# Attention sums of an LSTM layer taken per segment inside the recurrent pass

**Profiler page.** How to read it: one execution, slowest core, us unless ns; L and a number is a source line. 1 busy time by engine, 2 the same in 40 slices (tenths; PEclk the granted TensorE clock), 3 DMA queues, 4 the chain that set the end, 5 groups by cost and what they waited for, 6 DMA issues and landing times. The chain is left out here.

```text
span 1729.6 us, 20820 instructions
## 1 busy us (share of the span) xinstructions
PE 1571.7 (91%) x5238; PEld 787.0 (45%) x5238; DVE 1468.2 (85%) x1619; ACT 1026.3 (59%) x2093; POOL 1029.1 (59%) x455
## 2 busy tenths in 40 slices
PE   6999999999999999999999999999967779999963
PEld 2444344444343434444443434344322239999930
DVE  8417999999999999999999999999988965545579
ACT  2245666757575766667575757666676445545543
POOL 4024788787787888887877878878874730000012
PEclk9999999999999999999999999999988989999975
DMA  8976664756666656647566666566302011000002
GB/s 307 352 247 239 226 219 167 268 208 242 228 211 232 211 221 207 247 167 266 200 241 231 212 229 218 214 216 236 122 13 92 0 43 67 0 1 0 0 0 97
DMA packets 52072, 298.30 MB, mean 172 GB/s; under 512 B 5522, under 2 KB 5522, under 8 KB 19092
## 3 DMA queue, kind: packets, MB, share of 16 engines
q1 hardware_dynamic: 49680, 293.30, 47.8%
q10 hardware_dynamic: 2308, 4.20, 0.6%
HBM read 285.68 MB, written 11.80 MB: 172 GB/s over the span
## 5 line engine op out<-in xcount | busy, mean ns | idle before, releaser
L504 PE MATMUL bank<-ring,xh 128*128 128x512 f32 x2048 | 952.9, 593 | 15.5 <-DVE xh L971 15.2
L883 POOL TENSOR_TENSOR work<-work 128x1024 f32<-128x1024 f32 x210 | 516.5, 2460 | 238.9 <-DVE work L1064 232.6
L1103 DVE TENSOR_TENSOR_SCAN work<-bank,hstate,work 128x512 f32<-128x512 f32 x512 | 627.3, 1266 | 2.6 <-ACT bank L749 1.2
L504 PEld LDWEIGHTS bank<-ring,xh 128*128 128x128 f32 x2048 | 388.3, 190 | 458.9 <-issue 423.8
L749 ACT ACTIVATE bank<-work,a_neg 128x512 f32<-128x512 f32 x512 | 345.6, 688 | 303.3 <-DVE work L1103 303.0
L1056 DVE TENSOR_TENSOR work<-work,bank 128x1024 f32<-128x1024 f32 x256 | 309.6, 1214 | 59.9 <-PE bank L441 46.0
L441 PE MATMUL bank<-bc_parts,sel 96*128 96x512 bf16 x512 | 193.2, 386 | 33.9 <-DVE work L1064 25.6
L1064 DVE TENSOR_TENSOR work<-work,bank 128x1024 f32<-128x1024 f32 x182 | 216.2, 1194 | 0.0
L436 PE MATMUL bank<-work,w_sb 128*128 128x512 f32 (+2 forms) x352 | 185.0, 622 | 24.6 <-ACT work L665 11.2
L936 POOL TENSOR_TENSOR ring<-work,ring 128x512 f32 (+1 forms) x16 | 17.7, 1111 | 291.2 <-DVE ring L1214 289.3
L846 POOL TENSOR_TENSOR work<-work 128x1024 f32<-128x1024 f32 x48 | 113.3, 2360 | 79.9 <-ACT work L647 79.7
(11 more groups left out here) (141 smaller groups left out, 1441.9 us busy)
## 6 DMA issues: line engine op xcount, KB each, us to landing
ring<-adj_t SPq DMA_DIRECT2D x256, 1024.0 KB, 4.8
xh<-x_rows SPq DMA_DIRECT2D x16, 256.0 KB, 7.2
work<-x_t SPq DMA_DIRECT2D x16, 256.0 KB, 4.8
x_scratch<-work ACTq DMA_DIRECT2D x16, 256.0 KB, 5.4
work<-x_scratch SPq DMA_DIRECT2D x1, 4096.0 KB, 13.3
out_t<-ring SPq DMA_DIRECT2D x16, 256.0 KB, 2.2
xl_scratch<-work SPq DMA_DIRECT2D x13, 256.0 KB, 2.2
ring<-xl_scratch SPq DMA_DIRECT2D x1, 3328.0 KB, 13.1
```

Source lines behind the costliest of these rows:

```text
L504: last = nc.tensor.matmul(mixed[:, :], xn[:, j, :], a, start=(j == 0), stop=(j == BLK - 1))
L883: nc.gpsimd.tensor_tensor(out=acc, in0=hc[0] if n == 1 else acc, in1=hc[n % 2], op=ALU.add).then_inc(y_added, 1)
L1103: nc.vector.tensor_tensor_scan(hb[s % 2][:, h, :], da[h], dbu[s % 2][:, h, :], hstate[:, HV * s + h:HV * s + h + 1], ALU.mult, ALU.add).th ...
```

**Timings so far.**

| what | value |
|---|---|
| median of three runs | 1729.42 us |
| profiled execution: its own time / its span | 1731.43 us / 1729.6 us |
| mean granted TensorE clock | 0.965 of full speed |
| PE busy | 1571.7 us (91%) |
| DVE busy | 1468.2 us (85%) |
| ACT busy | 1026.3 us (59%) |
| POOL busy | 1029.1 us (59%) |
| DMA | 298.30 MB, mean 172 GB/s |
| first LSTM matmul | about 1422 us |
| last hidden state of the pass written | 1657.95 us |

**Reference program.**

```python
x = x + gnn(layernorm(x), adj, ...)              # adjacency product, then a Mamba block
h = lstm(layernorm(x))                           # 8192 steps, h is [N, 128]
g = argmax(h @ W_lin.T + b_lin, axis=-1)         # 0 or 1 per token
w = g[:, None] * h
inc = cumsum(w, axis=0)                          # over all tokens
prefix = inc - w
suffix = inc[-1:] - inc
x = x + 2.0 * h + prefix * fw_att + suffix * bw_att
```

**Modification.** The warm-up is left as it is but for the order of its out-gate matmuls. In the pass, each step now also does, for all 256 segments at the token just finished: the logits (PE), `2*h` (ACT), `2*h + x1` (POOL), and on DVE the selection `wsel`, a running sum `cum` for each segment, and two updates of `final`. These run also in a pass that turns out not to be the last; there is one pass here. Behind the pass stand one scan over the 256 segment sums, one constant per segment, and one addition per chunk. `x`, the residual and the output are held with the step as the outer index in each chunk; the host permutes them. The 2 x 2 banks of the out gate become two, so that its input matmul moves behind the hidden ones of the same step. The first input matmuls of the pass are issued ahead of the wait for the start states. `psq` and `prs` share their space with `sq` and `rs`.

```diff
-        out_gate = [[bank[4], bank[7]], [bank[5], bank[6]]]
-        l_bank = [bank[5], bank[6]]
+        out_gate = [bank[4], bank[5]]
+        l_bank = [bank[6], bank[7]]
...
-            ops.tensor_tensor(out=dest.rearrange("p (t s) -> p s t", s=SPC), in0=xd.rearrange("p (s t) -> p s t", s=SPC),
-                              in1=prs.rearrange("p (s t) -> p s t", s=SPC), op=ALU.mult).then_inc(xl_ready, 1)
+            ops.tensor_tensor(out=dest, in0=xd, in1=prs, op=ALU.mult).then_inc(xl_ready, 1)
...
-                        nc.gpsimd.tensor_tensor(out=yv, in0=yv, in1=sz[q], op=ALU.mult).then_inc(y_ready, 1)
+                        nc.gpsimd.tensor_tensor(out=by_step(yp), in0=by_token(yv), in1=by_token(sz[q]), op=ALU.mult).then_inc(y_ready, 1)
...
 # TensorE, in the pass
+            def out_part(t, b, alone=False):
+                last = nc.tensor.matmul(out_gate[b][:, 0:HS], W("w_ih", 3 * D, 4 * D), inputs(t, b), start=True, stop=alone)
+                if not alone:
+                    last = nc.tensor.matmul(out_gate[b][:, 0:HS], W("w_hh", 3 * D, 4 * D), hs[:, t, b * HS:(b + 1) * HS],
+                                            start=False, stop=True)
+                last.then_inc(out_gate_ready, 1)
...
+            def logits(u, q, earlier):
+                pe.wait_ge(wsel_ready, earlier + u + 1)
+                nc.tensor.matmul(l_bank[q][:, 0:NSEG], wlin, hs[:, u + 1, :], start=True, stop=True).then_inc(logit_ready, 1)
...
                 for e in range(2):
                     for b in range(2):
                         if not (from_zero and e == 0):
                             hidden_part(t + e, e, b, 0 if first and e == 0 else done + 2 * (t + e) + (b - 1))
+                        if earlier is not None and b == 1 and not (first and e == 0):
+                            logits(t + (e - 1), 1 - e, earlier)
                         if not (last_pair and e == 1):
                             input_part(t + e + 1, 1 - e, b)
...
-            def chunk(i, q):
-                wait(pe, wsel_ready, i - 1)
-                nc.tensor.matmul(l_bank[q][:, :], wlin, hs[:, 1:SEG + 1, bass.ds(i * SPC, SPC)],
-                                 start=True, stop=True).then_inc(logit_ready, 1)
 # ScalarE, after the two halves of a step
+            def double(u, q, earlier):
+                act.wait_ge(a_ready, earlier + u + 1)
+                nc.scalar.activation(h2[q], hs[:, u + 1, :], ACT.Copy, scale=2.0).then_inc(h2_ready, 1)
 # GpSimd
+                        pool.wait_ge(h2_ready, SEG * pn + (t + e + 1))
+                        nc.gpsimd.tensor_tensor(out=final[:, :, cols], in0=by_chunk_seg(h2[e]), in1=x1_all[:, :, cols],
+                                                op=ALU.add).then_inc(a_ready, 1)
 # VectorE
+            def cell_step(t, done, between=None):
+                for b in range(2):
...
+                    nc.vector.tensor_tensor(out=c_st[:, seg], in0=ig_fc[b][:, 0:HS], in1=ig_fc[b][:, HS:2 * HS],
+                                            op=ALU.add).then_inc(cell_ready, 1)
+                    if between is not None:
+                        between[2 * b]()
+                    dve.wait_ge(tc_ready, done + b + 1)
+                    nc.vector.tensor_tensor(out=hs[:, t + 1, seg], in0=sg[b][:, 2 * HS:3 * HS], in1=tc[b],
+                                            op=ALU.mult).then_inc(hid_ready, 1)
+                    if between is not None:
+                        between[2 * b + 1]()
...
+                def select(u, q):
+                    dve.wait_ge(logit_ready, done + u + 1)
+                    nc.vector.scalar_tensor_tensor(out=wsel[q], in0=l_bank[q][:, 0:NSEG], scalar=tie, in1=hs[:, u + 1, :],
+                                                   op0=ALU.is_gt, op1=ALU.mult).then_inc(wsel_ready, 1)
+                def accumulate(u, q):
+                    dve.wait_ge(wsel_ready, done + u + 3)
+                    nc.vector.tensor_tensor(out=cum[q], in0=cum[1 - q], in1=wsel[q], op=ALU.add).then_inc(cum_ready, 1)
+                def own_term(u, q):
+                    cols = bass.ds(u * SPC, SPC)
+                    dve.wait_ge(a_ready, done + u + 3)
+                    nc.vector.scalar_tensor_tensor(out=final[:, :, cols], in0=by_chunk_seg(wsel[q]), scalar=negfw,
+                                                   in1=final[:, :, cols], op0=ALU.mult, op1=ALU.add).then_inc(e_ready, 1)
+                def sum_term(u, q):
+                    cols = bass.ds(u * SPC, SPC)
+                    dve.wait_ge(e_ready, done + u + 1)
+                    dve.wait_ge(cum_ready, SEG * pn + pn + u + 2)
+                    nc.vector.scalar_tensor_tensor(out=final[:, :, cols], in0=by_chunk_seg(cum[q]), scalar=fwbw,
+                                                   in1=final[:, :, cols], op0=ALU.mult, op1=ALU.add).then_inc(fin_ready, 1)
+                def side(u, q):
+                    return [lambda: select(u, q), lambda: accumulate(u, q), lambda: own_term(u, q), lambda: sum_term(u, q)]
...
+                with dve.Fori(2, SEG - 1, 2) as t:
+                    for e in range(2):
+                        cell_step(t + e, hid_base + 2 * (t + e), side(t + (e - 2), e))
...
+                for last in (SEG - 2, SEG - 1):
+                    for part in side(last, last % 2):
+                        part()
+                nc.vector.tensor_tensor_scan(inc[:, 1:1 + NSEG], cum[1], cum[1], inc[:, 0:1], ALU.add,
+                                             ALU.bypass).then_inc(inc_ready, 1)
+                dve.wait_ge(inc_ready, pn + 1)
+                nc.vector.tensor_tensor(out=bw_total, in0=inc[:, NSEG:1 + NSEG], in1=V("bw"), op=ALU.mult).then_inc(total_ready, 1)
+                dve.wait_ge(total_ready, pn + 1)
+                nc.vector.tensor_scalar(k_seg, inc[:, 0:NSEG], fwbw, bw_total, ALU.mult, ALU.add).then_inc(k_ready, 1)
...
             for i in range(NC):
-                o = fin_all[:, i * CH:(i + 1) * CH]
-                dve.wait_ge(bwd_done, i + 1)
-                nc.vector.scalar_tensor_tensor(out=o, in0=o, scalar=bw_total, in1=x1_all[:, i * CH:(i + 1) * CH],
-                                               op0=ALU.add, op1=ALU.add).then_inc(out_ready, 1)
+                o = final[:, i, :].rearrange("p (t s) -> p t s", s=SPC)
+                add = k_seg[:, i * SPC:(i + 1) * SPC].unsqueeze(1).broadcast_to([P, SEG, SPC])
+                nc.vector.tensor_tensor(out=o, in0=o, in1=add, op=ALU.add).then_inc(out_ready, 1)
```

More of the change, by code:

```diff
@@ L185, in build, with by_token, by_step @@
         xt = [carve(CH) for _ in range(2)]
-        x1c, xd, psq, prs = (carve(CH) for _ in range(4))
+        x1c, xd = carve(CH), carve(CH)
+        psq, prs = sq, rs
+        yp = halves(carve(W2))
         xlc = carve(CH)
         c_one = carve(CH)
+        def by_token(ap):
+            return ap.rearrange("p h (s t) -> p h s t", s=SPC)
+        def by_step(ap):
+            return ap.rearrange("p h (t s) -> p h s t", s=SPC)
         sq_rows = work[:, 0:GB * D].rearrange("p (b d) -> p b d", d=D)
@@ L193, in build @@
         at[0] = 0
[L194 to L198, removed]
+        x1_all = carve(N).rearrange("p (c t) -> p c t", c=NC)
+        final = carve(N).rearrange("p (c t) -> p c t", c=NC)
+        assert at[0] <= pre_only
         at[0] = pre_only
@@ L215, in build, with by_chunk_seg @@
         bw_total = carve(1)
-        fin_all = ring[:, 0:N]
+        negfw = carve(1)
+        fwbw = carve(1)
+        wsel = [carve(NSEG) for _ in range(2)]
+        cum = [carve(NSEG) for _ in range(2)]
+        h2 = [carve(NSEG) for _ in range(2)]
+        inc = carve(1 + NSEG)
+        k_seg = carve(NSEG)
+        def by_chunk_seg(ap):
+            return ap.rearrange("p (c s) -> p c s", s=SPC)
         def W(name, lo=0, hi=None):
@@ L297, in iterations @@
                 step(k, k % 2, *flags(k))
[L299 to L305, removed]
         def wait_hc(eng, cs, n):
@@ L375, in _ @@
             sp.wait_ge(xl_ready, NC)
-            sp.dma_start(x1_all.rearrange("p (c t) -> p c t", c=NC), x1_dram.rearrange("c p t -> p c t")).then_inc(x1_in, 16)
+            sp.dma_start(x1_all, x1_dram.rearrange("c p t -> p c t")).then_inc(x1_in, 16)
             for i in range(NC):
                 sp.wait_ge(out_ready, i + 1)
-                sp.dma_start(out_t[i], fin_all[:, i * CH:(i + 1) * CH]).then_inc(out_done, 16)
+                sp.dma_start(out_t[i], final[:, i, :]).then_inc(out_done, 16)
             sp.wait_ge(out_done, 16 * NC)
@@ L428, in shared_step @@
                         pe.wait_ge(y_ready, k - 2)
-                        ins = [(W("w_out", h * D, (h + 1) * D), yv[:, h, :]) for h in range(HV)]
+                        ins = [(W("w_out", h * D, (h + 1) * D), yp[:, h, :]) for h in range(HV)]
                     elif name == "pcen":
@@ L523, in _, with inputs @@
             pe.reg_mov(go_on, 1)
[L525 to L528, removed]
+            def inputs(t, b):
```

(167 more changed lines are left out.)

48 lines of the change are left out of this document (9 added, 39 removed).

**Outcome.** Faster: a run takes 1.8% less time than it did.

The kernel after takes 1697.99 us (median of four runs, 1695.84 to 1702.92) against 1729.17 us before (the median with a fourth run beside the three above). The ratio is 0.9821 with a 95% interval of [0.9809, 0.9833]: 31 us less. The forecast was 1710 us (1698 to 1724), so the time lies on the lower bound of the range.

The account below looks back on a forecast made before the run. The prediction took TensorE to limit the pass before the change, and TensorE and DVE to be nearly full after it. Its sum was 1729.4 - 44 - 2 + 27 + 1 = 1711 us; it predicted 1710 us, 1698 to 1724 in 8 of 10 cases.

Parts of the forecast that it names:

- The chunk loops behind the pass cost 65.6 us, and 22 us take their place: 44 us saved.: Behind the pass: last side operations, scan, constants, sixteen additions and a DMA (22 us) replace chunk loops, removing about 44 us.
- The pass costs 27 us at 4.4 us a step.: In the pass: logits matmuls and four DVE operations raise the step from 3.57 to 4.4 us, 0.83 x 32 = 27 us.
- TensorE's 4.02 us for the matmuls: In each step of the pass: TensorE needs 4.02 us, with a logits pair over 256 columns at about 0.45 us.
- The 0.4 us on top: In each pass step: 4.4 us expected against TensorE's 4.02, with DVE waits, address registers and ACT's doubling named.
- Input matmuls ahead of the start states save 2 us.: At the start of the pass: issuing input matmuls ahead of the start states saves about 2 us more.
- The strided product costs 1 us at the drain.: Ahead of the LSTM: the strided product costs about 1 us at the drain.
- The way to end slower: In the pass: DVE's side operations and waits fall fully into the recurrent chain, 49 us, 1733 us; slower has chance 0.05.

**Why the prediction was right in direction and what in it missed.**

The main cause of the 31 us: the loops by chunk behind the pass are gone, 46.0 us from the last state to the end (71.66 to 25.66 us), and their work costs only 17.9 us inside the pass (114.5 to 132.4 us), because VectorE had idle time there, 64.73 us of work in 115. With the same operations run step by step in a loop behind the pass the kernel took 1745.8 us, 16 us more than before the change, though the pass fell back to 114.4 us. So for these operations it is the place that pays, and the segment form alone does not; whether wider operations behind the pass would have paid was not run. Most of the 17.9 us is TensorE's: with the GpSimd addition left out the pass was 127.6 us, 13.1 us above 114.5, and an estimate for the logits matmuls (31 steps at 0.45 us) is 14 us.

- "The chunk loops behind the pass cost 65.6 us, and 22 us take their place: 44 us saved." It was 46.0 us. The sixteen last additions took 9.72 us where 12 us had been put on them, 0.61 us from one to the next; behind the last of them it was 3.75 us to the end, where the last DMA had been put at 3.
- "The pass costs 27 us at 4.4 us a step." This is the term that was mis-sized: 17.9 us, 4.16 us in the steady steps. TensorE's 4.02 us for the matmuls was right. The 0.4 us on top had been put down to waits, address registers and ScalarE's doubling. What stands on top is 0.14 us. VectorE stood idle for only 10.6 us in the 132.4 us of the pass, about 0.3 us a step: in the step looked at, about half of its instructions start 0.03 to 0.09 us before the one ahead has ended by the profile, the others 0.03 to 0.09 us after it. Steps 0 and 1 also carry no side operations.
- What the prediction did not have at all is the GpSimd addition. It takes 0.89 us and holds up the product of the first half of the segments (input gate times candidate, forget gate times cell) on VectorE, 0.78 to 0.90 us in place of 0.43. With the addition left out the product is 0.42 to 0.43 us in every instance and the step 4.01 us; with the logits matmuls left out and the addition kept the step is 4.18 us and the kernel's time unchanged (1697.6 us); with both left out the step is about 3.7 us and the kernel takes 1684.5 us. So VectorE's loop with GpSimd in it sets the step, and TensorE is only 0.14 us behind: taking away one of them alone shortens the pass by 4.8 us (the addition) or by nothing (the logits), both together by 13.1 us. With the addition left out nothing stands above TensorE's load of 4.02 us, so the waits, the address registers and the doubling that the forecast named would have added nothing to it. Two errors of opposite sign met in the term, 0.4 us too much for those and nothing for the addition; by luck they brought its size nearer.
- "Input matmuls ahead of the start states save 2 us." With only these twelve matmuls put back behind the wait, the handover from the warm-up to the pass was 2.3 us longer in the trace (4.65 against 2.39 us), so this term was right. The clock is the larger part of it: behind the wait the twelve took 2.93 us at a granted clock of 0.50, ahead of it 1.50 us at 1.00. The whole change made the handover 4.2 us shorter, though (6.57 to 2.39 us); the other 1.9 us, from fewer matmuls ahead of the first gates and an earlier start, was not in the sum.
- "The strided product costs 1 us at the drain." It went from 1.22 to 1.88 us, and the later product that no longer permutes from 1.02 to 0.69 us, 0.33 us net. The warm-up ended 0.4 us earlier, but that is no finding: in the profiled executions of the kernel after and of the five kernels made from it its end lay anywhere from 1533.6 to 1539.6 us.
- The way to end slower, 5.1 us a step, did not come about. The side operations stand mostly where VectorE had waited for ScalarE: before the change it waited 0.24 to 0.26 us ahead of each product and 0.48 to 0.50 us ahead of each new state, 1.5 us a step.

Four differences lean the same way: 9.1 us in the pass, 2.0 us between the last state and the end, 2.2 us in the handover and 1.4 us ahead of it, 14.7 us in all. The sum of 1711.4 us and the span of 1696.9 us are 14.5 us apart (the sum began at 1729.4 us, the span before is 1729.6). That is why the time lies at the bound of the range; the 1.4 us is within what the part ahead of the pass varies by.

The Trainium skill, in "SBUF — State Buffer", section "Who interferes with whom", says that a VectorE instruction with two SBUF inputs contends with a GpSimd instruction that reads SBUF. The same page, section "Summary: rules for kernel authors", says that of such a pair the second to issue is blocked until the first is through. The traces agree: with the side operations behind the pass one and the same VectorE instruction takes 0.94 us beside GpSimd additions and 0.48 us after they have ended, and in two neighbouring steps of the full change the first product starts 0.27 and 0.37 us behind the start of the addition and ends 0.28 and 0.29 us after the addition's end.

**What to carry to other kernels.**

Work of an epilogue that depends on one step at a time is worth moving into a recurrent loop when the engine that would carry it idles there; price it by the new load of each engine for a step, and expect little on top of the fullest (here 0.14 us, where 0.4 had been put). Look for a GpSimd operation beside VectorE's instructions on the recurrence: here it, and not the fullest engine, set the step. When two limits are 0.14 us apart, as here, taking one away shows little or nothing, so take both away before either is called harmless. And compare the stretch that an edit touches: two profiled executions here differed by 4.6 us in the part ahead of it.

**What the runs showed of the hardware.**

- A 128x256 float32 VectorE operation with two inputs in SBUF took 0.42 to 0.48 us alone. One that started while a GpSimd addition of about 0.9 us was running ended 0.28 to 0.29 us after the addition, whenever it had started: it took up to 0.94 us, and only 0.44 us where it started just ahead of the addition's end. One that was already running when the addition started kept its 0.48 us (kernel after, 1600.41 us).
- With the side operations behind the pass, a copy over 255 columns went from 0.28 to 0.84 us beside the additions. The selection, with one tensor in PSUM and one in SBUF, took 0.47 us beside them and 0.48 us after them.
- After 2.8 us without work on TensorE the granted clock was 0.50, which is the level of 1.2 GHz, and twelve matmul instructions took 2.93 us; at a granted clock of 1.00 twelve took 1.50 us (kernel after, from 1534.38 us, at the end of the warm-up). In the kernel after, 2.0 us without work left the granted clock at 1.00.
